# A stack of four conditional residual layers: who issues the DMA transposes, and who the adapter loads

## The chip, the core and the metric

One core of a Trainium2 chip runs the whole program. The metric is the device time of one execution in microseconds (us).

## What is computed

The input x is 64 sequences of 64 rows and 1024 columns, in float32. Four layers follow, each added to its input:

```python
x = x + einsum('bct,bcd->bdt', x, W0[cond])                    # layer 0: a 64x64 matrix chosen per sequence
x = x + x @ W1.T + 0.5 * (x @ A1[label]) @ B1.T                # layer 1: one weight, low-rank part by label
x = x + einsum('bsi,boi->bso', x, W2[cond])                    # layer 2: a 1024x1024 weight ("adapter") of 16, by sequence
x = x + x @ W3.T + 2 * (top-2 gated low-rank part of 8 experts) # layer 3
```

The three 1024x1024 products are made in float16 with scaled high and low parts: high times high, high times low and low times high are summed.

## The kernel before

**Tiles.** Two sequences make a tile of 128 rows, so there are 32 tiles. The sequences are sorted by adapter first, so that an adapter is loaded once: the first ahead of the loop, the other 15 as "first adapters" of a tile each (N_1 is 1; no tile in this data has a second new one, N_2 is always 0).

**Steps.** Step t of the loop (t from 2 to 30; tile 31 has a step of its own behind the loop) does on TensorE: layer 1 of tile t, layer 3 of tile t-1, layer 2 of tile t. In layer 1 the transposes of tile t-1's x3 stand between the two halves of the product (`transposes(2, t-1)`, L1105). In layer 3 the gated low-rank part comes last: TensorE transposes it into psU (L1181), ScalarE copies it to hgT (`copy_hgT`, L506), and TensorE multiplies it (L1134) before layer 2 (L1227) begins. Every engine runs its own instructions strictly in the written order, and the engines meet at semaphores.

**Splitting.** Each of x1, x2 and x3 of a tile is split in the one buffer `parts`: VectorE finds the rows' maxima and a scale, ScalarE writes the high part (`high_part`, L471), VectorE the low part (L748). x1 and x2 are then transposed by a DMA from `parts` to x1T or x2T (`transpose_parts`, L497), and that DMA is issued by ScalarE. x3 is transposed by TensorE.

**Adapters.** `raw` holds one adapter in float32, in four chunks of 1 MB. SyncE loads them in `load_adapter` (L317), each chunk once both splits of the old one are done. ScalarE takes the maximum of each chunk ("bounds", L434; output goes to x1T or x3T, which are free then), VectorE joins them (L643), GpSimd takes the maximum over the partitions (L405), VectorE makes the scale, and the two engines write the high (L427) and the low part (L680). In VectorE's program the low part of x3 (L748) stands behind that scale.

**ScalarE's order in a step.** High part of x2 (L471), then `gate_exp` (L511, waits for top_ready from VectorE), transpose of x2, `copy_hgT`, high part of x1 of tile t+1, two bounds, transpose of x1, two bounds, high part of x3, three high parts of the adapter, copies of x3T. What an If or an address needs is read from the table `ctl` in SBUF by the engine's sequencer (`value_load`: TENSOR_LOAD and two register instructions).

Of the kernel before, what the change touches and what calls it, by code (L numbers as in the profile page):

```python
# [23 lines left out]
WCHUNK = 2048  # L24


def cond_stack_kernel(nc, x, ids, W0, W1, A1, B1, W2, W3, A3, B3, shape_consts, out):
# [11 lines left out]
    NT = B * C // P  # L39
# [13 lines left out]
    with ExitStack() as ctx:  # L53
# [6 lines left out]
        def sem(name):  # L60
            return ctx.enter_context(nc.semaphore(name))
# [5 lines left out]
        raw = sb("raw", [P, WN], F32)  # L67
# [113 lines left out]
        def over_w3(place):  # L181
# [45 lines left out]
        top_ready, exp_ready, hg_ready, hgT_copied = (  # L227
            sem(n) for n in ("top_ready", "exp_ready", "hg_ready", "hgT_copied"))
        out_ready = sem("out_ready")
        scale_chain = [sem(f"scale{n}_chain") for n in (1, 2, 3)]  # L230
        unscale_chain = sem("unscale_chain")
        unscale_ready = [sem(f"unscale{n}_ready") for n in (1, 2, 3)]
# [17 lines left out]
        def split_before(prior):  # L250

            return prior * NCHUNK + NCHUNK
# [19 lines left out]
        def xT_of(n, u):  # L272

            return xT[0] if n == 2 and is_last(u) else xT[n]
# [20 lines left out]
        @block.sync  # L295
        def _(sp):
            def load_x(u, batch_of):

                if not (isinstance(u, int) and u == 0):
                    sp.wait_ge(x_ready[0], u)  # L300
                for h in range(2):
                    b = batch_of(h)
                    rows = slice(h * C, h * C + C)
                    sp.dma_start(xin[rows, :], x[bass.ds(b, 1)].rearrange("b c d -> (b c) d")
                                 ).then_inc(x_loaded, 16)

            def load_w0(u, adapter_of):
                for h in range(2):
                    rows = slice(h * C, h * C + C)
                    sp.dma_start(w0[rows, rows], W0[bass.ds(adapter_of(h), 1)].rearrange("a c d -> (a c) d")  # L310
                                 ).then_inc(w0_loaded, 16)

            def tile_loads(u):
                load_x(u, lambda h: sp.value_load(batch[0:1, bass.ds(2 * u + h, 1)], min_val=0, max_val=B - 1))
                load_w0(u, lambda h: sp.value_load(w0id[0:1, bass.ds(2 * u + h, 1)], min_val=0, max_val=W2.shape[0] - 1))

            def load_adapter(u, which):  # L317

                flag, r, ad = ((N_1, R_1, AD_1), (N_2, R_2, AD_2))[which]
                n = sp.value_load(ctl[0:1, flag, bass.ds(u, 1)], min_val=0, max_val=1)  # L320
                prior = sp.value_load(ctl[0:1, r, bass.ds(u, 1)], min_val=0, max_val=W2.shape[0] - 1)
                a = sp.value_load(ctl[0:1, ad, bass.ds(u, 1)], min_val=0, max_val=W2.shape[0] - 1)
                with sp.If(n > 0):
                    for c in range(NCHUNK):
                        cols = slice(c * WCHUNK, c * WCHUNK + WCHUNK)

                        sp.wait_ge(whi_ready, split_before(prior) - NCHUNK + c + 1)
                        sp.wait_ge(wlo_ready, split_before(prior) - NCHUNK + c + 1)
                        sp.dma_start(raw[:, cols], W2[bass.ds(a, 1)].rearrange("a p n -> (a p) n")[:, cols]
                                     ).then_inc(raw_loaded[c], 16)  # L330

            def load_first_adapter():
                a = sp.value_load(ctl[0:1, AD_1, 0:1], min_val=0, max_val=W2.shape[0] - 1)
                for c in range(NCHUNK):
                    cols = slice(c * WCHUNK, c * WCHUNK + WCHUNK)
                    sp.dma_start(raw[:, cols], W2[bass.ds(a, 1)].rearrange("a p n -> (a p) n")[:, cols]
                                 ).then_inc(raw_loaded[c], 16)

            def load_w3():
                for c in range(NCHUNK):  # L340
                    cols = slice(c * WCHUNK, c * WCHUNK + WCHUNK)

# [40 lines left out]
            load_adapter(2, 0)  # L383
            store(0)
            with sp.Fori(2, NT - 1) as t:
                tile_loads(t + 1)
                load_adapter(t, 1)
                load_adapter(t + 1, 0)
                store(t - 1)
            load_adapter(NT - 1, 1)  # L390
            store(NT - 2)
            store(NT - 1)

            sp.wait_ge(stored, 32 * NT)
# [28 lines left out]
        def _(act):  # L423
# [64 lines left out]
                act.wait_ge(xT_done[n], u + 1)  # L488
                nc.scalar.copy(xT[n][:, HI], psT[:, HI]).then_inc(xT_ready[n], 8)

            def transpose_parts(n, u):

                act.wait_ge(lo_ready[n], u + 1)

                nc.scalar.copy(waited[:, :], onecol[:, :])
                act.drain()
                act.dma_start(xT_of(n, u)[:, :, :, :].rearrange("p a k n -> p (a k) n"),  # L497
                              parts[:, :, :].rearrange("p a n -> p (a n)"), transpose=True).then_inc(xT_ready[n], 16)

            def copy_lowT(u):  # L500
                act.wait_ge(lowT_done, u + 1)
# [70 lines left out]

            high_part(1, 1)
            gate_exp(0)
            transpose_parts(1, 1)
            copy_hgT(0)
            high_part(0, 2)
            transpose_parts(0, 2)

            act.wait_ge(fixed_lo, SMALL_CHUNKS + NCHUNK)  # L580

            def tile_end(t, n, prior, slot, unbounded):

                with act.If(n > 0):

                    act.wait_ge(l3_done, t)
                    bound_adapter(prior, over_x3T, unbounded)
# [8 lines left out]
            tile_end(1, n, prior, slot, range(NCHUNK))  # L596

            def tile_step(t, last):
                n, prior, slot = new_adapter(act, t, 0)
                with act.If(n > 0):  # L600
                    high_adapter(prior, slot, [3])
                high_part(1, t)
                second = has_second(act, t)
                if not last:
                    n, prior, slot = new_adapter(act, t + 1, 0)
                gate_exp(t - 1)
                transpose_parts(1, t)
                second_adapter(t, second)
                if last:
                    copy_hgT(t - 1)  # L610
                    high_part(2, t)
                    copy_transposed(2, t)
                    return
                copy_hgT(t - 1)
                high_part(0, t + 1)
                with act.If(n > 0):
                    bound_adapter(prior, over_x1T, [0, 1])
                transpose_parts(0, t + 1)
                tile_end(t, n, prior, slot, [2, 3])

            with act.Fori(2, NT - 1) as t:
                tile_step(t, False)
# [771 lines left out]
```

## Time and profile before

| | |
|---|---|
| median of 3 runs | 1403.8 us (1402.22 to 1408.68) |
| profiled execution | 1400.58 us, span of its instructions 1398.1 us |
| mean granted TensorE clock | 0.98 of full speed |
| TensorE matmuls busy | 1287.8 us (92%) |
| VectorE, ScalarE, GpSimd busy | 792.0, 495.9, 9.4 us |
| bytes moved by DMA | 144.63 MB, mean 103 GB/s |

Busy is what the engine executes; register, branch and DMA-issuing instructions are not in it. A share of 92% says that TensorE sets the time nearly everywhere, so that every microsecond for which it waits is added to the total.

### The profile page before, as it was taken

The page shows a single profiled execution, that of the slowest core. Times are in us where ns is not written, and L with a number is a line of the kernel's source. Part 1 is how long each engine was busy: PE and PEld are TensorE (multiplying, and loading weights), DVE is VectorE, ACT ScalarE, POOL GpSimd, SP SyncE. Part 2 cuts the span into 40 slices and gives each one's busy share as a digit, 9 for nine tenths or more (in the row PEclk, how much of TensorE's full clock was granted, in tenths as well). Part 3 has the DMA queues.
Part 4 walks back from the last instruction along what each step waited for, and adds up shares of the span by engine and source line. Part 5 has one row for each costly group of instructions (what it writes and reads, how often), then busy time and mean ns, then how long its engine had stood idle before and what let it go on. Part 6 is the DMA issues. An engine that isn't in the chain of part 4 may idle for free.

```text
span 1398.1 us, 25168 instructions
## 1 busy us (share of the span) xinstructions
PE 1287.8 (92%) x7415; PEld 671.5 (48%) x7416; DVE 792.0 (57%) x1735; ACT 495.9 (35%) x544; POOL 9.4 (1%) x36
## 2 busy tenths in 40 slices
PE   3689999998999998899988999998989998989977
PEld 2345444554544554455444544554545554545534
DVE  5874467445547555564755647545547456556452
ACT  5751444115133124523545233115143124152331
POOL 0000000000000000000000000000000000000000
PEclk8799999999999999999999999999999999999989
DMA  7505360252352244426453361252442242532501
GB/s 285 188 1 173 72 181 19 57 181 46 100 142 45 57 155 136 91 61 181 135 150 77 65 177 36 49 172 46 137 105 60 53 153 43 174 61 62 164 16 31
DMA packets 153669, 144.63 MB, mean 103 GB/s; under 512 B 135632, under 2 KB 135760, under 8 KB 144432
## 3 DMA queue, kind: packets, MB, share of 16 engines
q1 hardware_dynamic: 26768, 112.36, 25.6%
q10 hardware_dynamic: 126880, 31.99, 13.1%
q8 instruction: 13, 0.21, 0.1%
q14 instruction: 8, 0.07, 0.0%
HBM read 95.57 MB, written 16.78 MB: 80 GB/s over the span
## 4 chain that ended last, share of the span: by engine, by line
issue 84%; PE 8%; POOLq 5%; DVE 1%; DMA 1%; ACT 0%; POOL 0%; SPq 0%; DVEq 0%; ACTq 0%
PE psY L1120 4%; PE psZ L1227 2%; POOLq L259 1%; POOLq L260 1%; POOLq L258 1%; POOLq L263 1%; PE psS L1112 1%; DMA x1T<-parts 1%; PE psT L1105 0%; PE psY L1134 0%; DMA x2T<-parts 0%; POOLq L415 0%; ACT x1T L434 0%; PE psZ L1079 0%; POOLq L404 0%
## 5 line engine op out<-in xcount | busy, mean ns | idle before, releaser
L1120 PE MATMUL psY<-w,x1T 128*128 128x512 f16 x1584 | 362.0, 384 | 0.0
L1120 PE MATMUL psY<-w,x3T 128*128 128x512 f16 x1488 | 331.3, 379 | 0.9 <-DVE xs L763 0.9
L1227 PE MATMUL psZ<-w,x2T 128*128 128x512 f16 x1296 | 286.2, 381 | 1.7 <-DMA x2T<-parts 1.7
L1120 PEld LDWEIGHTS psY<-w,x1T 128*128 128x128 f16 x1584 | 154.5, 99 | 172.0 <-issue 8.3
L471 ACT ACTIVATE parts<-xs,scale 128x1024 f16<-128x1024 f32 x96 | 110.2, 1148 | 354.5 <-DVE scale L719 354.5
L1120 PEld LDWEIGHTS psY<-w,x3T 128*128 128x128 f16 x1488 | 145.5, 98 | 179.8 <-issue 13.7
L1227 PEld LDWEIGHTS psZ<-w,x2T 128*128 128x128 f16 x1296 | 125.2, 98 | 157.0 <-issue 11.6
L776 DVE SCALAR_TENSOR_TENSOR xs<-psZ,unscale,xs 128x1024 f32<-128x1024 f32 x32 | 41.1, 1284 | 241.1 <-PE psZ L1227 167.2
L748 DVE SCALAR_TENSOR_TENSOR parts<-xs,scale,parts 128x1024 f16<-128x1024 f32 x96 | 123.0, 1281 | 75.2 <-ACT parts L471 75.2
L427 ACT ACTIVATE w<-raw,wscale 128x2048 f32 (+1 forms) x64 | 124.7, 1995 | 96.6 <-DVE wscale L654 74.2
L680 DVE SCALAR_TENSOR_TENSOR w<-raw,wscale,w 128x2048 f32 (+1 forms) x64 | 147.8, 2348 | 14.6 <-issue 14.6
L714 DVE TENSOR_REDUCE rowmax<-xs 128x1 f32<-128x1024 f32 x96 | 117.1, 1220 | 2.8
L763 DVE SCALAR_TENSOR_TENSOR xs<-psY,unscale,xs 128x1024 f32<-128x1024 f32 x32 | 41.0, 1281 | 104.7 <-PE psY L1134 104.7
L1112 PE MATMUL psS<-a,x1T 128*128 128x160 f16 (+1 forms) x792 | 64.2, 241 | 34.1 <-DMA x1T<-parts 31.1
L434 ACT ACTIVATE x3T<-raw 128x2048 bf16<-128x2048 f32 x30 | 57.3, 1910 | 66.5 <-issue 66.0
L1112 PEld LDWEIGHTS psS<-a,x1T 128*128 128x128 f16 x792 | 58.5, 102 | 46.3 <-issue 40.4
L1105 PE MATMUL psT<-identh,parts 128*128 128x128 f16 x560 | 39.5, 227 | 33.0 <-DVE parts L748 25.3
L1079 PE MATMUL psZ<-xs,w 128*128 128x512 f32 x128 | 63.6, 620 | 1.1 <-DMA w<-in_W 1.1
L506 ACT CAST hgT<-psU 128x256 fp32r<-128x256 f32 x32 | 11.9, 372 | 146.5 <-PE psU L1181 146.5
L434 ACT ACTIVATE x1T<-raw 128x2048 bf16<-128x2048 f32 x30 | 57.1, 1904 | 0.5
L1105 PEld LDWEIGHTS psT<-identh,parts 128*128 128x128 f16 x560 | 34.9, 102 | 44.6 <-issue 40.8
L1134 PE MATMUL psY<-b,hgT 128*128 128x512 f32 x192 | 55.9, 426 | 0.0
(155 smaller groups left out, 846.1 us busy)
## 6 DMA issues: line engine op xcount, KB each, us to landing
raw<-in_W SPq DMA_DIRECT2D x64, 1024.0 KB, 6.6
xs<-in_x SPq DMA_DIRECT2D x64, 256.0 KB, 3.8
out<-xs SPq DMA_DIRECT2D x64, 256.0 KB, 3.2
w<-in_W SPq DMA_DIRECT2D x8, 1024.0 KB, 8.0
w<-in_W SPq DMA_DIRECT2D x64, 16.0 KB, 2.4
w<-in_A SPq DMA_DIRECT2D x1, 640.0 KB, 3.8
w<-in_A SPq DMA_DIRECT2D x1, 544.0 KB, 11.7
x3T<-in_B SPq DMA_DIRECT2D x1, 512.0 KB, 10.5
```

The lines of the kernel that those rows point to most:

```text
L427: nc.scalar.activation(dst(at, m), src[:, at:m], ACT.Copy, scale=scale_ap).then_inc(done, 1)
L434: nc.scalar.activation(over[:, 0:m - at], src[:, at:m], ACT.Abs, accum_out=partmax[:, column:column + 1]).then_inc(partmax_ready, adds)
L471: nc.scalar.activation(parts[:, HI, :], (x1, x2, x3_of(u))[n], ACT.Copy, scale=scale[:, n:n + 1]).then_inc(hi_ready[n], 1)
L680: nc.vector.scalar_tensor_tensor(out=lo(c, m), in0=src[:, c:m], scalar=scale_ap, in1=hi(c, m), op0=ALU.mult, op1=ALU.subtract).then_inc(lo ...
L714: nc.vector.tensor_reduce(rowmax[:, n:n + 1], src, X, ALU.max, apply_absolute_value=True).then_inc(scale_chain[n], 1)
L748: nc.vector.scalar_tensor_tensor(out=parts[:, LO, :], in0=src, scalar=scale[:, n:n + 1], in1=parts[:, HI, :], op0=ALU.mult, op1=ALU.subtra ...
L1079: last = nc.tensor.matmul(psZ[:, cols], w0[:, :], xin[:, cols], start=True, stop=True)
L1105: last = nc.tensor.transpose(psT[:, part, k, :], parts[:, part, k * P:k * P + P], identh[:, :])
L1112: last = nc.tensor.matmul(psS[:, 0:n], xt[:, xp, k, :], w[:, wp, k * n:k * n + n], start=(k == 0 and i == 0), stop=(k == K - 1 and i == 2))
L1120: nc.tensor.matmul(psY[:, n * BANK:n * BANK + BANK], xt[:, xp, k, :], w[:, wp, k * D + n * BANK:k * D + n * BANK + BANK], start=(k == 0 an ...
L1134: last = nc.tensor.matmul(psY[:, n * BANK:n * BANK + BANK], lhsT, b[:, n * BANK:n * BANK + BANK], start=False, stop=(i == len(terms) - 1))
L1227: last = nc.tensor.matmul(psZ[:, cols], xT[1][:, xp, k, :], weights2(v, wp, k, n), start=start, stop=stop)
```

## The change

SyncE now issues the DMA transposes of the loop and ScalarE the loads of the adapters. The copy and the drain ahead of a transpose go. ScalarE's `load_adapter` stands behind `gate_exp`: once for a second adapter of tile t, once for the first of tile t+1 where tile t has no second, and once more, behind `second_adapter`, where it has. All four bounds are taken in `tile_end`, behind the wait for l3_done.

```diff
@@ SyncE
-            def load_adapter(u, which):
-                ... (three value_loads)
-                with sp.If(n > 0):
-                    for c in range(NCHUNK):
-                        sp.wait_ge(whi_ready, split_before(prior) - NCHUNK + c + 1)
-                        sp.wait_ge(wlo_ready, split_before(prior) - NCHUNK + c + 1)
-                        sp.dma_start(raw[:, cols], W2[...][:, cols]).then_inc(raw_loaded[c], 16)
+            def transpose_parts(n, u):
+                sp.wait_ge(hi_ready[n], u + 1)
+                sp.wait_ge(lo_ready[n], u + 1)
+                sp.sem_inc(transpose_due, 1)
+                sp.dma_start(xT_of(n, u)[...], parts[...], transpose=True).then_inc(xT_ready[n], 16)
             with sp.Fori(2, NT - 1) as t:
                 tile_loads(t + 1)
-                load_adapter(t, 1)
-                load_adapter(t + 1, 0)
+                transpose_parts(1, t)
+                transpose_parts(0, t + 1)
                 store(t - 1)
@@ ScalarE
-            def transpose_parts(n, u):
-                act.wait_ge(lo_ready[n], u + 1)
-                nc.scalar.copy(waited[:, :], onecol[:, :])
-                act.drain()
-                act.dma_start(xT_of(n, u)[...], parts[...], transpose=True).then_inc(xT_ready[n], 16)
+            def load_adapter(u, which, wanted=lambda n, second: n > 0):
+                flag, r, ad = ((N_1, R_1, AD_1), (N_2, R_2, AD_2))[which]
+                n = act.value_load(ctl[0:1, flag, bass.ds(u, 1)], ...)
+                prior = act.value_load(ctl[0:1, r, bass.ds(u, 1)], ...)
+                a = act.value_load(ctl[0:1, ad, bass.ds(u, 1)], ...)
+                second = has_second(act, u if which else u - 1)
+                with act.If(wanted(n, second)):
+                    for c in range(NCHUNK):
+                        act.wait_ge(whi_ready, split_before(prior) - NCHUNK + c + 1)
+                        act.wait_ge(wlo_ready, split_before(prior) - NCHUNK + c + 1)
+                        act.dma_start(raw[:, cols], W2[...][:, cols]).then_inc(raw_loaded[c], 16)
             def tile_step(t, last):
                 gate_exp(t - 1)
-                transpose_parts(1, t)
+                load_adapter(t, 1)
+                if not last:
+                    load_adapter(t + 1, 0, lambda n, second: n > second)
                 second_adapter(t, second)
+                if not last:
+                    load_adapter(t + 1, 0, lambda n, second: n + second > 1)
                 copy_hgT(t - 1)
                 high_part(0, t + 1)
-                with act.If(n > 0):
-                    bound_adapter(prior, over_x1T, [0, 1])
-                transpose_parts(0, t + 1)
-                tile_end(t, n, prior, slot, [2, 3])
+                tile_end(t, n, prior, slot)
```

ScalarE's program in the loop, between the exponential of the gates and the copy of the gated part. Before, where no second adapter is taken (the branch goes past the rows left out):

```order
L511 ACTIVATE g<-top8,nmax 128x1 [waits top_ready]
L495 COPY waited<-onecol 128x1 [waits lo2_ready]
L497 DMA_TRANSPOSE x2T<-parts 128x16x128
L514 COMPARE_AND_BRANCH
...
L506 CAST hgT<-psU 128x256 [waits hgT_done]
```

Now, the first and the second of three such blocks; TENSOR_LOAD and "ISA x2" are one value_load, and the branch goes past the four loads where none is wanted:

```order
L513 ACTIVATE g<-top8,nmax 128x1 [waits top_ready]
L489 TENSOR_LOAD ctl
L489 ISA x2
L490 ISA
L490 TENSOR_LOAD ctl
L490 ISA x2
...
L264 TENSOR_LOAD ctl
L264 ISA x2
L493 COMPARE_AND_BRANCH
L497 ISA
L499 ISA [waits wlo_ready,whi_ready]
L499 DMA raw<-in_W2 128x2048
```

The third block stands directly ahead of the copy:

```order
L264 TENSOR_LOAD ctl
L264 ISA x2
L493 REGISTER_ALU
L493 COMPARE_AND_BRANCH
...
L508 CAST hgT<-psU 128x256 [waits hgT_done]
```

Where one DMA issue and one branch stood between L511 and L506, twelve value_loads and four branches stand now, with the issues of four 1 MB loads where tile t+1 brings a new adapter.

SyncE's program in the loop, behind the loads of w0. Before (one of two such blocks, then the store):

```order
L322 TENSOR_LOAD ctl
L322 ISA x2
L323 COMPARE_AND_BRANCH
L327 ISA
L329 ISA [waits wlo_ready,whi_ready]
L329 DMA raw<-in_W 128x2048
...
L351 ISA [waits out_ready]
L351 TENSOR_LOAD batch
L351 ISA x2
L352 ISA
L352 DMA out<-xs 64x1024
```

Now:

```order
L323 DMA_TRANSPOSE x2T<-parts 128x16x128 [waits hi2_ready,lo2_ready]
L320 REGISTER_ALU
L323 DMA_TRANSPOSE x1T<-parts 128x16x128 [waits hi1_ready,lo1_ready]
L345 ISA [waits out_ready]
L345 TENSOR_LOAD batch
L345 ISA x2
L346 ISA
L346 DMA out<-xs 64x1024
```

Both transposes of a step stand ahead of the store of tile t-1 on SyncE, and each waits there only for its own two parts.

## Rows read from the trace of the kernel before

**Rows 1.** Waits, whole span: who waited for what, us in total, times, longest

```profile
PE psS L1112 <- DMA x1T<-parts: 31.1, 15, 3.3
PE psT L1105 <- DVE parts L748: 25.3, 14, 2.7
DVE wmax L643 <- ACT x3T L434: 2.8, 4, 1.0
```

**Rows 2.** Busy time by engine, three steps: start:end, length, busy (instructions), clock, DMA

```profile
483.36:522.41 39.05, 39.05 (x225) 20.54 (x224) 18.82 (x47) 7.55 (x11) 0.00 (x0) 1.00 0.53 162
522.41:567.24 44.83, 41.08 (x225) 20.74 (x224) 27.34 (x56) 20.99 (x23) 0.60 (x2) 0.96 0.51 141
318.35:361.68 43.33, 39.62 (x225) 20.30 (x224) 27.24 (x56) 19.82 (x21) 0.60 (x2) 1.00 0.28 49
```

**Rows 3.** Timeline of the step from 522.41, after layer 2: start, length, engine, [idle before]

```profile
534.41 1.83 PE L1112 MATMUL psS<-a,x1T 128*128 128x160 f16 x24 [1.47 <-DMA x1T<-parts]
...
536.08 5.34 PE L1120 MATMUL psY<-w,x1T 128*128 128x512 f16 x24
...
543.71 1.06 PE L1105 MATMUL psT<-identh,parts 128*128 128x128 f16 x16 [2.29 <-DVE parts L748]
```

**Rows 4.** Timeline of ScalarE, 510.3 to 524

```profile
510.43 1.15 ACT L471 ACTIVATE parts<-xs,scale 128x1024 f16<-128x1024 f32 x1 [4.51 <-DVE scale L719]
513.78 0.29 ACT L511 ACTIVATE g<-top,nmax 128x1 f32<-128x1 f32 x1 [2.21 <-DVE nmax L818]
...
519.91 0.37 ACT L506 CAST hgT<-psU 128x256 fp32r<-128x256 f32 x1 [5.75 <-PE psU L1181]
```

**Rows 5.** Timeline of TensorE, 518 to 533

```profile
520.81 1.75 PE L1134 MATMUL psY<-b,hgT 128*128 128x512 f32 x6
522.41 10.53 PE L1227 MATMUL psZ<-w,x2T 128*128 128x512 f16 x48
```

**Rows 6.** value_loads on ScalarE, 510.3 to 513: durations (ns), first and last start

```profile
L263 ACTq TENSOR_LOAD <-ctl x1: 274/274/274, 510.5 to 510.5; - x1
...
L260 ACTq TENSOR_LOAD <-ctl x1: 275/275/275, 512.3 to 512.3; - x1
```

**Rows 7.** The same, whole span

```profile
L258 ACTq TENSOR_LOAD <-ctl x60: 272/279/1990, 116.9 to 1342.2; - x60
...
L260 ACTq TENSOR_LOAD <-ctl x60: 273/276/282, 119.7 to 1343.3; - x60
```

**Rows 8.** Timeline of SyncE, 492 to 502: loads of w0 and of an adapter

```profile
492.85 1.76 SPq L310 DMA_DIRECT2D w<-in_W  x2
499.15 2.29 SPq L329 DMA_DIRECT2D raw<-in_W  x4
```

**Rows 9.** Timelines of three steps whose own tile brought a new adapter

```profile
355.72 0.29 ACT L511 ACTIVATE g<-top,nmax 128x1 f32<-128x1 f32 x1 [3.78 <-DVE nmax L818]
...
360.08 1.29 PE L1134 MATMUL psY<-b,hgT 128*128 128x512 f32 x4
...
560.18 0.29 ACT L511 ACTIVATE g<-top,nmax 128x1 f32<-128x1 f32 x1 [3.78 <-DVE nmax L818]
...
565.64 1.75 PE L1134 MATMUL psY<-b,hgT 128*128 128x512 f32 x6
...
687.82 0.29 ACT L511 ACTIVATE g<-top,nmax 128x1 f32<-128x1 f32 x1 [3.77 <-DVE nmax L818]
...
692.20 1.75 PE L1134 MATMUL psY<-b,hgT 128*128 128x512 f32 x6
```

**Rows 10.** Last step with a new adapter: timeline, and clock in the stretch behind it

```profile
1334.15 1.87 PE L1105 MATMUL psT<-identh,parts 128*128 128x128 f16 x16 [3.24 <-issue]
...
1334.15:1340.50 6.35, 6.34 (x29) 3.37 (x30) 5.79 (x8) 6.24 (x5) 0.00 (x0) 0.54 0.02 4
```

**Rows 11.** The instructions on x1T: issue to landing of its transposes; a bound's length

```profile
L434 ACT ACTIVATE x1T<-raw x30: 1892/1906/1911, 149.8 to 1314.0; 128x2048 bf16<-128x2048 f32 x30
...
DMA to landing us min/median/max: 4.3/6.9/10.3
```

More of the change, by code:

```diff
@@ L229, in cond_stack_kernel @@
         out_ready = sem("out_ready")
+        transpose_due = sem("transpose_due")
         scale_chain = [sem(f"scale{n}_chain") for n in (1, 2, 3)]
@@ L315, in tile_loads @@
                 load_w0(u, lambda h: sp.value_load(w0id[0:1, bass.ds(2 * u + h, 1)], min_val=0, max_val=W2.shape[0] - 1))
-            def load_adapter(u, which):
[L319 to L322, printed above, removed]
-                with sp.If(n > 0):
-                    for c in range(NCHUNK):
-                        cols = slice(c * WCHUNK, c * WCHUNK + WCHUNK)
-                        sp.wait_ge(whi_ready, split_before(prior) - NCHUNK + c + 1)
-                        sp.wait_ge(wlo_ready, split_before(prior) - NCHUNK + c + 1)
-                        sp.dma_start(raw[:, cols], W2[bass.ds(a, 1)].rearrange("a p n -> (a p) n")[:, cols]
-                                     ).then_inc(raw_loaded[c], 16)
+            def transpose_parts(n, u):
+                sp.wait_ge(hi_ready[n], u + 1)
+                sp.wait_ge(lo_ready[n], u + 1)
+                sp.sem_inc(transpose_due, 1)
+                sp.dma_start(xT_of(n, u)[:, :, :, :].rearrange("p a k n -> p (a k) n"),
+                             parts[:, :, :].rearrange("p a n -> p (a n)"), transpose=True).then_inc(xT_ready[n], 16)
             def load_first_adapter():
@@ L382, in _ @@
             tile_loads(2)
-            load_adapter(2, 0)
+            transpose_parts(1, 1)
+            transpose_parts(0, 2)
             store(0)
@@ L386, in _ @@
                 tile_loads(t + 1)
[L387 to L388 removed]
+                transpose_parts(1, t)
+                transpose_parts(0, t + 1)
                 store(t - 1)
[L390 removed]
+            transpose_parts(1, NT - 1)
             store(NT - 2)
@@ L489, in copy_high_transposed @@
                 nc.scalar.copy(xT[n][:, HI], psT[:, HI]).then_inc(xT_ready[n], 8)
-            def transpose_parts(n, u):
-                act.wait_ge(lo_ready[n], u + 1)
-                nc.scalar.copy(waited[:, :], onecol[:, :])
-                act.drain()
-                act.dma_start(xT_of(n, u)[:, :, :, :].rearrange("p a k n -> p (a k) n"),
-                              parts[:, :, :].rearrange("p a n -> p (a n)"), transpose=True).then_inc(xT_ready[n], 16)
+            def load_adapter(u, which, wanted=lambda n, second: n > 0):
+                flag, r, ad = ((N_1, R_1, AD_1), (N_2, R_2, AD_2))[which]
+                n = act.value_load(ctl[0:1, flag, bass.ds(u, 1)], min_val=0, max_val=1)
+                prior = act.value_load(ctl[0:1, r, bass.ds(u, 1)], min_val=0, max_val=W2.shape[0] - 1)
+                a = act.value_load(ctl[0:1, ad, bass.ds(u, 1)], min_val=0, max_val=W2.shape[0] - 1)
+                second = has_second(act, u if which else u - 1)
+                with act.If(wanted(n, second)):
+                    for c in range(NCHUNK):
+                        cols = slice(c * WCHUNK, c * WCHUNK + WCHUNK)
+                        act.wait_ge(whi_ready, split_before(prior) - NCHUNK + c + 1)
+                        act.wait_ge(wlo_ready, split_before(prior) - NCHUNK + c + 1)
+                        act.dma_start(raw[:, cols], W2[bass.ds(a, 1)].rearrange("a p n -> (a p) n")[:, cols]
+                                     ).then_inc(raw_loaded[c], 16)
             def copy_lowT(u):
@@ L574, in _, with tile_end @@
             gate_exp(0)
-            transpose_parts(1, 1)
+            load_adapter(2, 0)
             copy_hgT(0)
             high_part(0, 2)
-            transpose_parts(0, 2)
             act.wait_ge(fixed_lo, SMALL_CHUNKS + NCHUNK)
-            def tile_end(t, n, prior, slot, unbounded):
+            def tile_end(t, n, prior, slot):
                 with act.If(n > 0):
                     act.wait_ge(l3_done, t)
-                    bound_adapter(prior, over_x3T, unbounded)
+                    bound_adapter(prior, over_x3T)
                 high_part(2, t)
@@ L595, in _ @@
             n, prior, slot = new_adapter(act, 2, 0)
-            tile_end(1, n, prior, slot, range(NCHUNK))
+            tile_end(1, n, prior, slot)
             def tile_step(t, last):
```

## The prediction

> **What bounds the kernel now.** I read the page first, then the waits, the busy time step by step, and last the timelines of single steps. TensorE is busy 92% of the span, so a saving counts only where TensorE waits. In a step without a new adapter it never does: 39.05 us long, 39.05 busy [rows 2]. A step in front of a tile with a new adapter takes 43.33 us, or 44.83 where the granted clock falls to half speed (1.2 of 2.4 GHz) for a while [rows 2]; the difference of 1.5 us is what such a fall costs. TensorE waits there in two places, in 15 steps: for the DMA transpose of x1T, 31.1 us in all, and for the low part of x3, 25.3 us [rows 1].
>
> The two waits are not independent. In the step from 522.41, TensorE ends layer 2 at 532.94 (522.41 + 10.53) [rows 5]; from there a chain runs: VectorE makes x3 and joins the bounds, GpSimd takes the maximum over the partitions, then come the scale and the low part of x3, and TensorE's transposes start at 543.71 [rows 3]. That is 10.8 us, whatever TensorE does meanwhile, and it has only 1.83 + 5.34 us of matmuls to fill it. The waits of 1.47 and 2.29 us add up to what is left. If x1T came in time, the first would be gone and the second would be 3.8 us. The last adapter shows it: its transposes of x3 start after one wait of 3.24 us, and the clock falls to 0.54 over the stretch behind [rows 10].
>
> **What the change removes.** ScalarE loses the issues of the transposes and two bounds ahead of that of x1. x1T then lands in time, and by the sum above that alone gains nothing. Where ScalarE came late with the bounds the gain is real: 2.8 us in all [rows 1]. x2T is issued a little over 1 us earlier, behind it nobody waits but in the last step (some 1.5 us; I leave it out).
>
> The four bounds now stand in one row behind l3_done. Each is 1.9 us [rows 11] and about 0.2 for its read-out, together 8.4 us; they run beside layer 2 (10.53 us, [rows 5]) and the making of x3 behind it. So they cost nothing; if the loads landed more than 2 us later than l3_done allows, the join of the bounds would be late, and the 10.8 us chain with it.
>
> **What it adds on ScalarE.** This is the term that decides. Behind `gate_exp` the sequencer now executes twelve value_loads, four branches (one with a drain) and, ahead of a new adapter, four DMA issues, and only then reaches `copy_hgT`. Nothing of it can be done earlier: ScalarE sat idle for 4.51 us until L471 started at 510.43, and the value_loads that stand behind it start at 510.5 [rows 4, 6]. The sequencer doesn't pass a waiting instruction.
>
> The Trainium skill ("Perfetto Trace Analysis", the section on DVE and Act engine instructions) says that such an instruction is pushed into a wait queue and the sequencer goes on to the next one. By that rule the value_loads would run under the waits ahead and cost nothing; the row of 510.5 speaks against it here.
>
> Price of a value_load: 0.6 us from L263 to L260 (three in 1.8 us, [rows 6]), 0.55 where no register instruction stands ahead (two in 1.1, [rows 7]). The program has seven or eight of the cheap kind: about 6.6 us. Branches and the drain I put at 0.25 us each, 1.25 in all. That makes 7.85 us. Bounds: twelve cheap ones and no branch are 6.4; SyncE took 4.54 us, from 494.61 to 499.15, for six value_loads and two branches [rows 8], which makes 9.1 for twelve. The four loads' issues: no load is issued by ScalarE before; SyncE's four take 2.29 us plus the registers around them [rows 8], and I take 2.67 in all. Below that I see nothing; the dearest ScalarE issue that isn't crowded is a transpose, and twice the price is my upper end.
>
> **When the copy is needed.** TensorE wants hgT at 520.81 [rows 5], 7.03 us behind gate_exp's start at 513.78 [rows 4]. The copy takes 0.37 [rows 4]. So gate_exp + 7.85 + 0.37 + 0.05 for the semaphore is 8.27: TensorE stops 1.25 us. Ahead of a new adapter it is 10.94, a stop of 3.9 us. In a step whose own tile brought an adapter, gate_exp comes later, because VectorE's last low part stands ahead of it: 4.36, 5.46 and 4.38 us ahead of the need [rows 9], so 3.9 us without a load, and 5.5 to 6.6 with one.
>
> Counting the 29 steps of the loop by the order of the loads in the trace: 4 plain ones, 11 ahead of a new adapter, 10 behind one, 4 both. 4 x 1.25 + 11 x 3.9 + 10 x 3.9 + 4 x 6.2 = 5 + 43 + 39 + 25 = 112 us. The last step has four value_loads only and keeps its slack. Behind each stop is layer 2, which TensorE fills alone, so all of it lengthens the step.
>
> **The clock.** 25 stops last 3.9 us or more, some 3.5 of them visible as idle since the modelled matmul ends overlap it. The nearest row is the 3.24 us wait behind which the clock fell [rows 10]; I take a fall at each: 25 x 1.5 = 37 us. The single wait of 3.5 to 3.8 us ahead of the transposes of x3 does the same in all 15 steps. Step by step the granted clock fell there in 5 of the 15 so far ([rows 2] has one of either kind): ten more falls. They slow layer 1, not VectorE, so gate_exp comes 1.1 us earlier against TensorE (5.46 for 4.36, [rows 9]): net 0.4 each, 4 us.
>
> **The new places of the DMAs.** SyncE issues x1T's transpose when the low part is done, now about 527.4 in this step (the copy at 524.3, then 3 us for both parts as before), needed at 532.94 + 3.9 = 536.8. It lands 4.3 to 10.3 us behind its issue [rows 11]: in time but at the very worst. The loads start about 5 us behind gate_exp, when x2T's transpose, issued 6 us earlier, has landed, and are all down some 12 us later, ahead of the last bound. The store now waits on SyncE behind x1T's issue; it lands near the end of layer 2, where it also landed before. I price all three at nothing, and up to 3 us in each of 15 steps for the upper end.
>
> One more rule of the Trainium skill ("DMA: Bandwidth & Descriptors", "Issuing engines are not separate DMA queues") says that issuing from another engine saves only the sequencer's time, usually small beside the transfer. By that alone the change would be worth next to nothing. Here it is the sequencer's time that is on the path.
>
> **Sum.** 112 + 37 + 4 - 3 = 150 us on the profiled execution's 1400.6 gives 1551; its time lies 3 us under the median of the runs, which is inside what runs differ by. I forecast 1550 us.
>
> **Rivals.**
> - *Stops without clock falls* (0.17): the step of 43.33 us waited about as long as that of 44.83 in all and kept its clock [rows 2], so these stops may not bring a fall each. 1400.6 + 112 - 3 = 1510 us.
> - *Later still* (0.13): loads, transpose and store get in each other's way on the DMA engines, or an issue on ScalarE costs twice. The transpose's spread of 4.3 to 10.3 us speaks for it, the time left against it. 3 us in 15 steps: 1595 us.
> - *Cheaper reads* (0.06): value_loads at 0.53 us and nearly free branches, falls in half the stops; 29 x 1.45 = 42 us less, and 19: 1490 us.
> - *Nothing is gained or lost* (0.05): the sequencer does run ahead of waiting instructions, so that the copy starts at its old time, and x1T's wait only moves to x3's transposes: 1400 us. This is what the wait queue of the Trainium skill's page ("Perfetto Trace Analysis", named above) would make of it. The start at 510.5 [rows 6] speaks against it.
> - *Faster* (0.04): the copy is in time, and the chain over GpSimd shrinks by what ScalarE gains, so that the 31.1 us at x1T go and nothing takes their place: 1370 us. It decides at the point where copy_hgT starts less than 7.0 - 0.4 us behind gate_exp, 4.0 in the steps behind a new adapter; and the 10.8 us chain, which starts at layer 2's end and not at ScalarE, speaks against it.
>
> **How the numbers follow.** My forecast has 0.55 and by the bounds of the reads (6.4 to 9.1 us) its own range is 1515 to 1590. Leaving out the last three cases and the far end of the dearer one, the range is 1495 to 1600. A change within 0.5%, 7 us, is about what a measurement of this kernel can't tell from none. Faster 0.04, same 0.05, slower 0.91.
>
> **What the profile should show.** hgT's copy 8 us behind gate_exp in plain steps and 10.5 ahead of an adapter; a new wait of TensorE at L1134 for that copy, 29 times, 100 us or more; no wait for x1T, and some 50 us at the transposes of x3; mean clock near 0.94; plain steps of 40.3 us and steps ahead of an adapter near 50. If the copy starts on time, everything here is wrong; if the waits are there and the clock stays, it is 1510.

## The result, and the profile after

The changed kernel takes 1570.11 us (median of 4 runs, 1568.33 to 1576.65), the kernel before 1404.73 us in the same comparison: the ratio is 1.118, interval 1.116 to 1.1201. The forecast was 1550 us in a range of 1495 to 1600. The profiled execution spans 1569.4 us, 171.3 more than before.

The busy time of TensorE, from the first part of the page of the changed kernel:

```profile
PE 1351.2 (86%) x7415; PEld 698.1 (44%) x7416; DVE 794.0 (51%) x1735; ACT 489.3 (31%) x483; POOL 9.3 (1%) x36
```

The same 7415 matmuls took 1287.8 us before. So 63.4 us of the 171.3 are longer busy time of the same matmuls, at a mean granted clock of 0.936 after 0.98 (some 10 of these are stops that the modelled ends of the matmuls hide, as worked out below), and 107.9 are idle time of TensorE. Where it is idle the waits show (changed kernel, whole span: total, times, longest):

```profile
ACT hgT L508 <- issue: 278.8, 29, 11.3
...
PE psY L1136 <- ACT hgT L508: 107.6, 29, 5.8
...
PE psT L1107 <- DVE parts L750: 56.2, 15, 4.3
...
DVE xs L778 <- DMA out<-xs: 7.6, 1, 7.6
```

The second row is the new wait of TensorE, for the copy of hgT. The first says why the copy is late: ScalarE "waited for nothing", in other words its sequencer was busy, 29 times. The third is the wait for the low part of x3, 25.3 us before; the wait for the DMA on x1T, 31.1 us before [rows 1], is gone. 31.1 + 25.3 = 56.4 became 56.2. The last row is one late store of a tile near the start of the run; the row matters because it stays at one here, and in two experiments it doesn't.

Three steps in a row, from layer 2 to layer 2: start:end, length, busy of TensorE, weight loads, VectorE, ScalarE and GpSimd, clock, DMA (they answer to [rows 2]):

```profile
494.28:536.74 42.46, 40.78 (x272) 21.42 (x272) 18.03 (x46) 6.20 (x8) 0.00 (x0) 0.97 0.24 50
536.74:581.08 44.34, 40.26 (x225) 21.00 (x224) 19.57 (x47) 6.20 (x8) 0.00 (x0) 0.98 0.38 109
581.08:633.63 52.55, 42.87 (x224) 22.24 (x223) 28.43 (x56) 21.88 (x20) 0.60 (x2) 0.92 0.39 122
```

The first has no adapter in it and still takes 42.46 us, 3.3 more than the same step before:

```profile
444.20:483.36 39.16, 39.16 (x273) 21.15 (x272) 19.81 (x47) 7.57 (x11) 0.00 (x0) 1.00 0.25 54
```

The second issues the loads of an adapter; the third splits that adapter and issues the next. What the ends of the three look like on TensorE, and the wait for x3 in the third (start, length, [idle before]):

```profile
535.23 1.66 PE L1136 MATMUL psY<-b,hgT 128*128 128x512 f32 x6 [1.68 <-ACT hgT L508]
...
578.62 2.65 PE L1136 MATMUL psY<-b,hgT 128*128 128x512 f32 x6 [4.08 <-ACT hgT L508]
...
603.06 1.88 PE L1107 MATMUL psT<-identh,parts 128*128 128x128 f16 x16 [3.97 <-DVE parts L750]
...
630.90 2.93 PE L1136 MATMUL psY<-b,hgT 128*128 128x512 f32 x6 [5.71 <-ACT hgT L508]
```

Behind the two long stops the same matmuls are slower: six of L1136 took 1.75 us before [rows 5], here 2.65 and 2.93. Behind the short one of 1.68 us they are not (1.66).

ScalarE ahead of the first of these stops (it answers to [rows 4]), then its reads of `ctl` in this stretch by line, with shortest, median and longest in ns:

```profile
567.16 0.29 ACT L513 ACTIVATE g<-top,nmax 128x1 f32<-128x1 f32 x1 [2.20 <-DVE nmax L820]
573.30 2.23 ACTq L499 DMA_DIRECT2D raw<-in_W  x4
578.20 0.37 ACT L508 CAST hgT<-psU 128x256 fp32r<-128x256 f32 x1 [10.74 <-issue]
```

```profile
L489 ACTq TENSOR_LOAD <-ctl x3: 275/277/278, 567.2 to 575.8; - x3
L490 ACTq TENSOR_LOAD <-ctl x3: 273/277/974, 567.9 to 576.3; - x3
L491 ACTq TENSOR_LOAD <-ctl x3: 276/277/616, 569.2 to 576.9; - x3
```

The copy starts 11.04 us behind the exponential. Two things are to be seen. The first read starts at 567.2, with the exponential and not earlier. And of the three reads of L490 one took 974 ns, of L491 one 616, where the others took 0.28 us. SyncE's queue has this next to it:

```profile
566.36 1.83 SPq L323 DMA_TRANSPOSE x2T<-parts  x1
```

### The profile page after: what moved, and what is told of

Same layout as the page of the kernel before. It is cut to its first block, busy times and chain, and to the rows that moved or that the text cites. A ratio compares the mean times of both kernels' runs of the same rounds, so it can differ in the third digit from the quotient of the medians.

```text
span 1569.4 us, 25593 instructions
## 1 busy us (share of the span) xinstructions
PE 1351.2 (86%) x7415; PEld 698.1 (44%) x7416; DVE 794.0 (51%) x1735; ACT 489.3 (31%) x483; POOL 9.3 (1%) x36
## 4 chain that ended last, share of the span: by engine, by line
issue 86%; PE 6%; POOLq 4%; DVE 1%; ACTq 1%; DMA 0%; ACT 0%; DVEq 0%; POOL 0%; SPq 0%
PE psY L1122 2%; PE psZ L1229 2%; POOLq L260 1%; POOLq L261 1%; POOLq L259 1%; POOLq L264 1%; PE psY L1136 0%; PE psS L1114 0%; DMA x2T<-parts 0%; ACTq L490 0%; POOLq L410 0%; DVE xs L765 0%; DVE rowmax L716 0%; ACTq L491 0%; PE psT L1107 0%
## 5 line engine op out<-in xcount | busy, mean ns | idle before, releaser
L1122 PE MATMUL psY<-w,x1T 128*128 128x512 f16 x1584 | 373.9, 393 | 0.0
L1229 PE MATMUL psZ<-w,x2T 128*128 128x512 f16 x1296 | 304.8, 398 | 1.1 <-issue 1.1
L1122 PEld LDWEIGHTS psY<-w,x1T 128*128 128x128 f16 x1584 | 158.1, 101 | 180.5 <-issue 23.3
L1229 PEld LDWEIGHTS psZ<-w,x2T 128*128 128x128 f16 x1296 | 130.2, 103 | 174.3 <-issue 39.4
L1136 PE MATMUL psY<-b,hgT 128*128 128x512 f32 x192 | 77.7, 560 | 107.6 <-ACT hgT L508 107.6
L429 ACT ACTIVATE x3T<-raw 128x2048 bf16<-128x2048 f32 x60 | 114.6, 1910 | 30.9 <-PE psY L1136 29.5
L1136 PEld LDWEIGHTS psY<-b,hgT 128*128 128x128 f32 x192 | 48.0, 266 | 131.8 <-ACT hgT L508 121.9
L1107 PE MATMUL psT<-identh,parts 128*128 128x128 f16 x560 | 46.3, 249 | 64.3 <-DVE parts L750 56.2
L1107 PEld LDWEIGHTS psT<-identh,parts 128*128 128x128 f16 x560 | 40.6, 113 | 76.2 <-issue 72.6
```

Source lines behind the costliest of these rows:

```text
L429: nc.scalar.activation(over[:, 0:m - at], src[:, at:m], ACT.Abs, accum_out=partmax[:, column:column + 1]).then_inc(partmax_ready, adds)
L1107: last = nc.tensor.transpose(psT[:, part, k, :], parts[:, part, k * P:k * P + P], identh[:, :])
L1122: nc.tensor.matmul(psY[:, n * BANK:n * BANK + BANK], xt[:, xp, k, :], w[:, wp, k * D + n * BANK:k * D + n * BANK + BANK], start=(k == 0 an ...
L1136: last = nc.tensor.matmul(psY[:, n * BANK:n * BANK + BANK], lhsT, b[:, n * BANK:n * BANK + BANK], start=False, stop=(i == len(terms) - 1))
L1229: last = nc.tensor.matmul(psZ[:, cols], xT[1][:, xp, k, :], weights2(v, wp, k, n), start=start, stop=stop)
```

## The experiments

Ratios are to the kernel before, run on the same chip.

**1. The reads alone.** The kernel before, with nothing of the change but the twelve reads, unused, behind the issue of x2T's transpose on ScalarE.

```diff
                 transpose_parts(1, t)
+                if not last:
+                    for _ in range(3):
+                        new_adapter(act, t + 1, 0)
+                        has_second(act, t)
                 second_adapter(t, second)
```

> The kernel before, with twelve value_loads on ScalarE behind the issue of x2T's transpose and ahead of the copy of hgT; nothing they read is used, and no DMA moves. Theory (the sequencer's work behind gate_exp is what costs): the copy starts about 2.2 + 6.6 = 8.8 us behind gate_exp, TensorE stops at L1134 by 2.2 us in the 15 steps whose tile brought no adapter and by 3.6 to 4.9 in the 14 others, some 90 us, and the clock falls behind the longer stops: 1500 to 1530 us. Rival (the cost comes from the DMAs' new places or the bounds): nothing of that is here, 1400 to 1410 us.

Measured: 1579.47 us, ratio 1.124 (1.1221 to 1.1258), clock 0.93. Its waits and ScalarE's timeline:

```profile
PE psY L1138 <- ACT hgT L506: 109.9, 29, 5.8
PE psT L1109 <- DVE parts L752: 49.7, 15, 4.1
```

```profile
529.39 0.29 ACT L511 ACTIVATE g<-top,nmax 128x1 f32<-128x1 f32 x1 [2.21 <-DVE nmax L822]
...
529.81 1.94 ACTq L497 DMA_TRANSPOSE x2T<-parts  x1
539.42 0.37 ACT L506 CAST hgT<-psU 128x256 fp32r<-128x256 f32 x1 [9.66 <-issue]
```

No DMA was moved and no bound, and a loss of the full size is there, 9 us more than in the changed kernel. So the reads alone are enough for it. The two stops are not made up alike: here the issue of x2T's transpose (1.94 us) stands ahead of the reads, in the changed kernel four branches and, in 15 steps, the issues of the loads stand among them. I expected 1500 to 1530 with the copy 8.8 us behind the exponential; it came at 10.0 here (9.7 to 10.7 over the steps), which lengthens all 29 stops, and the time is 49 us above the range.

**2. The loads back on SyncE.** The changed kernel, with `load_adapter` ahead of the transposes on SyncE as it was before. Transposes on SyncE and late bounds remain.

```diff
 SyncE
                 tile_loads(t + 1)
+                load_adapter(t, 1)
+                load_adapter(t + 1, 0)
                 transpose_parts(1, t)
 ScalarE
                 gate_exp(t - 1)
-                load_adapter(t, 1)
-                ... (both blocks of t + 1 too)
                 second_adapter(t, second)
```

> The changed kernel with the adapters' loads back on SyncE, ahead of the two transposes; bounds at the tile's end as in the changed kernel. Theory: no stop at L1136's counterpart for hgT; no wait for x1T; the wait at the transposes of x3 is 3.6 to 3.8 us in all 15 steps in front of a new adapter (about 55 us), with a fall of the clock behind most of them: 1400 to 1415 us. Rival (transposes on SyncE or the bounds in one row cost): clearly above 1430 us. Second rival (the two waits are independent, so x1T's 31 us are gained): about 1370 us.

Measured: 1410.49 us, ratio 1.0039 (1.0025 to 1.0052). There is no wait for hgT and none for a DMA on x1T; this one has taken its place:

```profile
PE psT L1120 <- DVE parts L763: 56.8, 15, 4.5
```

So 160 of the 165 us hang on where the adapters' loads are issued, with the reads and branches that belong to them. The rest of the change is worth 5.3 us, on the slow side: x1T is in time, and TensorE waits the same 56 us one place later. The time is inside the 1400 to 1415 that I expected.

**3. The bounds alone.** The kernel before, with all four bounds in `tile_end`; transposes and loads stay where they were.

```diff
-                with act.If(n > 0):
-                    bound_adapter(prior, over_x1T, [0, 1])
                 transpose_parts(0, t + 1)
-                tile_end(t, n, prior, slot, [2, 3])
+                tile_end(t, n, prior, slot, range(NCHUNK))
```

> The kernel before with the four bounds at the tile's end alone: transposes stay with ScalarE, loads with SyncE. x1T's transpose is then issued 4 us earlier, ahead of the store. Theory (the two waits of TensorE in front of a new adapter are one): the wait for x1T is gone (31.1 us before), the one at x3's transposes grows from 25.3 to about 55 us, falls of the clock come behind most of the 15: 1400 to 1415 us, as with the loads back on SyncE. Rival (x1T's 31 us are gained): about 1375 us.

Measured: 1415.83 us, ratio 1.0069 (1.0056 to 1.0081). Again:

```profile
PE psT L1103 <- DVE parts L746: 56.3, 15, 4.2
```

One wait of 4 us in place of two of 2 costs 10 us, though their sum is the same: the clock went from 0.98 to 0.963. The granted clock is at half speed beside all 15 of these waits (3.7 to 4.2 us each); in the kernel before it was in 5 of the 15 steps. The time is 0.8 us above the range.

**4. One block less.** The changed kernel without the third block, which would fetch the first adapter of tile t+1 behind a second one; this data has no such tile.

```diff
                 second_adapter(t, second)
-                if not last:
-                    load_adapter(t + 1, 0, lambda n, second: n + second > 1)
```

> The changed kernel without the third block of value_loads behind second_adapter (it would load the next tile's adapter where the tile has a second new one, which this data never has). It takes away 4 value_loads and a branch, 2.3 us by the changed kernel's trace. Theory: the copy starts 6.3 us behind gate_exp without a load and 8.8 with one; no stop in the 4 plain steps, 1.3 us in 10, 2.2 in 11, some 3.8 in 4, 50 us in all in place of 118, with falls of the clock behind the 4 only: 1465 to 1490 us. Rival (the loads' and transposes' new places cost): less than 30 us under the changed kernel.

Measured: 1501.21 us, ratio 1.0684 (1.0668 to 1.0699), 69 us for four reads and a branch per step. Waits, and from one step SyncE's queue and VectorE's making of x3:

```profile
DVE xs L776 <- DMA out<-xs: 139.6, 14, 10.7
...
PE psT L1105 <- DVE parts L748: 81.2, 15, 6.7
...
PE psY L1134 <- ACT hgT L508: 41.2, 25, 3.4
```

```profile
554.67 5.91 SPq L323 DMA_TRANSPOSE x1T<-parts  x1
561.95 1.89 SPq L346 DMA_DIRECT2D out<-xs  x2
```

```profile
566.33 1.28 DVE L776 SCALAR_TENSOR_TENSOR xs<-psZ,unscale,xs 128x1024 f32<-128x1024 f32 x1 [9.85 <-DMA out<-xs]
```

The copy came 6.2 us behind the exponential without loads and 8.7 with them, 2.3 earlier than in the changed kernel, and the stops fell by 66 us, as reckoned. Part of it was given back, so that the time is 11 us above the range. The other part of the 69 us is the clock: the same 7415 matmuls were busy for 1319.3 us, after 1351.2 in the changed kernel. ScalarE's loads now start 2.3 us nearer to x1T's transpose; its issue, with three of the four loads still in flight, held SyncE for 5.91 us, the store behind it landed at 566.3, 2 us after layer 2 had ended (564.3), and VectorE, which waits for that store before it makes x3, came late with the low part: 81.2 us in place of 56.2. This is the third place of the forecast, priced at nothing there; in the changed kernel it is hidden by the very stops that cost so much: there the store of the step at 581 landed at 590.8, ahead of layer 2's end at 592.2.

**5. The loads behind the copy.** The changed kernel, with one block of `load_adapter(t + 1, 0)` behind `copy_hgT` and x1's high part.

```diff
-                if not last:
-                    load_adapter(t + 1, 0, ...)   (both)
                 copy_hgT(t - 1)
                 high_part(0, t + 1)
+                load_adapter(t + 1, 0)
                 tile_end(t, n, prior, slot)
```

> The changed kernel with the load of the next tile's adapter in one block only, behind copy_hgT and the high part of x1, still issued by ScalarE; one block of four value_loads stays ahead of the copy. Theory: the copy starts when the gated transposes are done, so no stop of TensorE for hgT; but the loads land some 4 us later, the bounds end 2 to 4 us late and the wait at x3's transposes grows from 3.8 to about 7 us in 15 steps: 1440 to 1475 us. Rival (loads on ScalarE's queue cost wherever they stand): above 1530 us.

Measured: 1519.45 us, ratio 1.0802 (1.0774 to 1.083). The stops at hgT are gone, but:

```profile
DVE xs L775 <- DMA out<-xs: 249.9, 16, 17.9
ACT x3T L429 <- DMA raw<-in_W: 164.5, 60, 6.5
...
PE psS L1111 <- DMA x1T<-parts: 105.4, 15, 8.6
PE psT L1104 <- DVE parts L747: 41.0, 15, 3.4
```

```profile
557.75 11.88 SPq L323 DMA_TRANSPOSE x1T<-parts  x1
570.82 1.90 SPq L346 DMA_DIRECT2D out<-xs  x2
```

The transpose was issued together with the four 1 MB loads. Its issue lasted 11.88 us, and it landed 16.1 us behind its start, where it takes 4.3 alone. I had expected 1440 to 1475 and late bounds; the bounds did wait (second row), but TensorE waited for x1T first. The rival with above 1530 was not reached either.

**6. Work in the stop.** The changed kernel with 15 matmuls of no use (3.4 us) ahead of the multiplication of hgT.

```diff
+                for _ in range(15):
+                    nc.tensor.matmul(psS[:, :], xT[2][:, HI, 0, :], w3[:, HI, 0:BANK], start=True, stop=True)
                 for n in range(HALVES):
                     low_rank3(v, n)
```

> The changed kernel with fifteen additional matmuls of 512 columns (3.2 us, into a bank of psS that nobody reads) ahead of TensorE's multiplication of the gated part, in every step. They fill the stop and change no wait. If the falls of the clock cost what I say (1.5 us each, most of 25 falls at this place): the idle time at that place drops to under 3 us per step, those falls go, and in spite of up to 1.3 us too much work in the four plain steps the time is 1530 to 1550 us. Rival (the clock costs nothing to speak of, the stops are all): 1570 to 1580 us.

Measured: 1545.33 us, ratio 1.0998 (1.0979 to 1.1016), 25 us less than the changed kernel with 450 matmuls more. This is inside the 1530 to 1550 expected. ScalarE's lateness is unchanged; the clock is 0.969 instead of 0.936:

```profile
ACT hgT L508 <- issue: 279.9, 29, 11.4
...
PE psY L1136 <- ACT hgT L508: 21.1, 15, 2.5
```

The granted clock was at half speed in 20 stretches of the run, 42 in the changed kernel; beside the stops for hgT 2 are left of 23. TensorE's busy time rose by 58.9 us (1351.2 to 1410.1), though the 450 matmuls alone are 102 (30 times 3.40): the others ran 43 us faster.

**7. The reads ahead of the transpose.** As in experiment 1, but between the exponential and x2T's transpose, for a question that the profile raised: why are some reads three times as long? One run.

```diff
                 gate_exp(t - 1)
+                (the twelve reads)
                 transpose_parts(1, t)
```

> The kernel before with the same twelve unused value_loads on ScalarE as in the run with reads only, but between the exponential of the gates and the issue of x2T's transpose, so that no transpose is being issued when they begin. If it is the issue of a DMA transpose that slows the first reads behind it, no read in this place takes over 0.3 us and the transpose is issued 7.3 to 7.9 us behind the exponential (the copy then 1.2 to 1.6 us later still, since the drain and the issue stand behind the reads). If the slow ones come from something else (the first access of that engine to the table, VectorE's chain of small instructions beside it), two of the twelve stay at 0.4 to 1.0 us. Time in either case 1560 to 1600 us.

Measured: 1548.04 us. One stretch of reads, and what stands around it:

```profile
L258 ACTq TENSOR_LOAD <-ctl x3: 284/284/287, 516.1 to 520.4; - x3
L263 ACTq TENSOR_LOAD <-ctl x3: 282/284/284, 517.7 to 522.1; - x3
```

```profile
516.07 0.29 ACT L511 ACTIVATE g<-top,nmax 128x1 f32<-128x1 f32 x1 [2.21 <-DVE nmax L822]
522.60 0.19 ACT L495 COPY waited<-onecol 128x1 f32<-128x1 f32 x1 [6.24 <-issue]
```

Twelve reads in 6.5 us, none slow. Over the whole run 2 of ScalarE's 558 reads took over 0.4 us, in experiment 1 57 of 558, in the changed kernel 62 of 566, all of them during a transpose's issue or within 2.5 us behind it; the 62 of the changed kernel last 50.1 us in all, 32.9 more than as many of 0.277. So the reads' place was as I expected, but the sum was not: the transpose is issued 6.8 us behind the exponential (expected 7.3 to 7.9), and the time is 31 us under experiment 1 and 12 us under the lowest that I expected. A single execution carries that comparison.

**8 and 9. x3 ahead of the adapter.** Can the wait of 56 us be had? VectorE writes x3's low part, and the routed part of layer 1, ahead of the scale of the adapter; once on experiment 2, once on the kernel before.

```diff
                 split_scale(2, t)
-                with dve.If(n > 0):
-                    weight_scale_end(prior, slot)
                 split_low(2, t)
                 make_low(t + 1)
                 with dve.If(n > 0):
+                    weight_scale_end(prior, slot)
                     adapter_low(prior, slot, range(NCHUNK - 1))
```

> Loads back on SyncE, transposes on SyncE, bounds at the end as in e2, and VectorE makes the low part of x3 and of layer 1's low rank ahead of the adapter's scale, so that TensorE's transposes of x3 no longer wait for GpSimd. Theory: neither x1T nor x3 is waited for (56 us and the falls behind them gone); VectorE then comes late with x2 and the gates after it splits the adapter, so a new wait of 1 to 3 us in some 14 steps takes part of it back: 1355 to 1385 us. Rival (the chain over GpSimd isn't what TensorE waits for there): 1405 to 1415 us.

> The kernel before with VectorE's new order alone (x3's low part ahead of the adapter's scale); transposes, loads and bounds as before. Theory: the 25 us at x3's transposes go, the 31 us for x1T stay and are now the wait that counts: 1370 to 1390 us, slower than the kernel that has the transposes on SyncE too. Rival: 1400 to 1410 us.

Measured: 1417.5 us, ratio 1.0089 (1.0074 to 1.0104), and 1410.56 us, ratio 1.0042 (1.0027 to 1.0056). Both missed, by 32 and by 21 us. The wait for x3 is gone in both, and ScalarE is late instead: it writes three quarters of the adapter's high part before it copies lowT. Experiment 8's row, then experiment 9's two:

```profile
PE psY L1148 <- ACT lowT L523: 60.6, 16, 4.2
```

```profile
PE psY L1133 <- ACT lowT L502: 31.5, 15, 4.1
PE psS L1111 <- DMA x1T<-parts: 25.6, 14, 3.5
```

**10. The adapter's split spread out.** On experiment 8: ScalarE writes one quarter, copies x3T and lowT, then writes the others; VectorE writes its quarters one at a time between the parts of the tile, the sum of x1 moves ahead of the last, and SyncE issues the loads behind x2T's transpose.

```diff
 ScalarE, tile_end
-                    high_adapter(prior, slot, [0, 1, 2])
+                    high_adapter(prior, slot, [0])
                 copy_transposed(2, t)
                 copy_lowT(t + 1)
+                with act.If(n > 0):
+                    high_chunks(slot, [1, 2])
 VectorE, tile_step (and adapter_low [0] in tile_end)
-                    adapter_low(prior, slot, [NCHUNK - 1])
+                    adapter_low(prior, slot, [1])
                 split_low(1, t)
+                with dve.If(n > 0):
+                    adapter_low(prior, slot, [2])
                 make_gates(t - 1)
+                if not last:
+                    add_x1(t + 1)
+                with dve.If(n > 0):
+                    adapter_low(prior, slot, [3])
```

> A version made from what the first eight runs showed. From e7: transposes and loads on SyncE, bounds at the end, low part of x3 ahead of the adapter's scale. New: ScalarE writes only the first high part of the adapter ahead of the copies of x3T and lowT, the next two behind them; VectorE spreads the four low parts (one at the tile's end, one behind x2's scale, one behind x2's low part, one behind x1 of the next tile); SyncE issues the load behind x2's transpose where the tile itself brought an adapter. Theory: of the 4 us for which TensorE waited in e7 for lowT behind three high parts, nothing is left, and the falls of the clock with it; a wait of about 1 us for the last low part may come ahead of layer 2: 1345 to 1375 us. Rival (ScalarE and VectorE have no room for it in the step, so a wait of the old length comes back elsewhere): 1400 us or more.

Measured: 1402.19 us, ratio 0.9968 (0.9957 to 0.9979), clock 0.987, the one version that beats the kernel before, by 0.3%; far from the 1345 to 1375 that I expected, and inside the rival's 1400 or more (the wait comes back elsewhere). One step in front of an adapter, and the largest wait:

```profile
522.73:565.36 42.63, 39.69 (x224) 20.36 (x224) 26.18 (x52) 20.52 (x19) 0.60 (x2) 1.00 0.27 57
```

```profile
PE psU L1204 <- DVE hgp L866: 28.0, 15, 6.3
```

The clock is kept (1.00), but now the gates are late, behind the third quarter.

**11. The gates ahead of the third quarter.**

```diff
                 split_low(1, t)
-                with dve.If(n > 0):
-                    adapter_low(prior, slot, [2])
                 make_gates(t - 1)
                 ...
                 with dve.If(n > 0):
-                    adapter_low(prior, slot, [3])
+                    adapter_low(prior, slot, [2, 3])
```

> The interleaved version with one thing moved: VectorE writes the third quarter of the adapter's low part behind the gates and the sum of x1, with the fourth, not ahead of the gates. In the interleaved version TensorE waits 1.5 us for the gated part in 17 steps and each such step takes 42.2 us or more, against 39.05 for a step that waits for nothing. Theory (what is left of the adapter's price is this one stop and the clock's fall behind it): that wait is gone, the steps of 42.3 us come to 39.1 to 40.5, mean clock 0.99 or more, 1402 - 17 x 2 to 3 = 1350 to 1372 us. Rival (the stop only moves on: layer 2 then waits for the low part, or x1's split comes late and with it its transpose): 1390 to 1405 us.

Measured: 1412.92 us, ratio 1.0043 (1.0029 to 1.0057). The mechanism of the rival held, though the time is 8 us above its 1390 to 1405: the wait for the gates is gone but for one, and layer 2 waits for VectorE (this program's L1248). It had been 1.5 us in 15 steps (not 17, as I wrote ahead of the run); the new one is 2.4 to 3.2 us (4.8 in the last step), and the clock is back at 0.969.

```profile
PE psZ L1248 <- DVEq L717: 31.0, 11, 4.8
...
PE psU L1202 <- DVE hgp L866: 4.0, 1, 4.0
```

## Why the forecast came out near, and where it was off

**The mechanism held.** The reads sit between gate_exp and copy_hgT, nothing runs them earlier, and TensorE stops for the copy 29 times. Experiment 1 has the loss without any other part of the change, experiment 2 has the rest without the loss. The sum was 150 us on the profiled execution and 171.3 were measured; the 21 between them stand in the next paragraphs. The first read starts with the instruction ahead of it, at 567.2. By the wait queue of the Trainium skill ("Perfetto Trace Analysis", DVE / Act Engine Instruction) it would have started under the waits ahead; neither kernel's trace shows that on ScalarE. And the rule that issuing from another engine saves only sequencer time, usually small beside the transfer ("DMA: Bandwidth & Descriptors", Issuing engines are not separate DMA queues), of the Trainium skill too, has its exception in experiment 2: 160 us for one sequencer's time, with the same bytes moved.

**The price of the reads was too low.** 7.85 us from gate_exp to the copy was forecast, 8.6 measured in the steps without a load. The slow reads beside the transpose's issue add about 1.06 us a step (32.9 us over 31 steps), so that the rest was put 0.3 too high. The loads' issues were forecast at 2.67, measured 2.45.

**The stops were the term too small.** The visible gaps are 1.65 us in 4 steps, 4.1 in 11, 3.2 in 10 and 5.7 in 4. The modelled ends of the matmuls hide 0.36 us more of each: in the step of 42.46 us L1136 starts 9.07 us behind gate_exp, which less the 7.03 of the forecast is 2.04, and the gap reads 1.68. That makes 2.0, 4.5, 3.6 and 6.1 us, against 1.25, 3.9, 3.9 and 6.2, and 118 us in all against 112. In the steps behind a new adapter the copy is 0.75 us later, but it is also wanted later, 5.4 us behind gate_exp for 4.36, since layer 1 ran at the lower clock and VectorE didn't. The forecast had counted that 1.1 us in its clock term, for ten steps. With these 11 us in the stops, where they belong, it had 101 us of stops, and 118 were measured. The 17 us between them are the 0.75 us of a later copy in 29 steps (22), less the 1.1 us by which four more steps than the forecast's ten wanted it later.

**The clock's term came out about right, though not every stop has a fall.** Booked the same way, the forecast had 35 falls of 1.5 us, 52 in all (it wrote 37 + 4 because it took the 11 us off here). The 171.3 us less 118 leave 53. The granted clock was at half speed in 42 stretches, 9 before; 33 more at 1.5 us are 50. All 15 waits at x3 and the 15 stops of 4.1 us and more have such a stretch beside them. Of the ten stops of 3.2 us two have none, and the four short ones of 1.6 to 1.7 us have none. The clock of 0.97 in the step of 42.46 us is left from the stop of 3.2 us ahead of it: 39.16 + 2.0 would have been 41.2 us. For such steps the forecast had 40.3 and no fall. Experiment 6 shows the term from the other side.

**The two waits were one chain, as forecast.** 31.1 + 25.3 became 56.2 here, 56.8 in experiment 2, 56.3 in experiment 3. The 2.8 us to be gained from late bounds don't show up in any total; with the 17 us of the stops and 1 of the clock that makes the 21.

**Pricing the DMAs' new places at nothing** was right for this kernel only: no x1T and no store but one near the start comes late in it, because layer 2 ends late too. In experiment 4 their places cost 25 us (81.2 for 56.2), in experiment 5 some 90 (105.4 + 41.0 for the 56.8 of experiment 2), without the clock.

What stays open: why a read is slow beside a transpose's issue, and whether a split of the adapter that leaves no engine late can be ordered at all. VectorE is busy 26 us of a 42 us step, and each of the four orders that I tried moved the wait to another of its results or of ScalarE's.

## What to carry to other kernels

Count what a sequencer does, not only what its engine does: twelve register reads cost 6.5 us where the engine's row shows idle time, and it is the first instruction behind them that somebody waits for. Give such reads to a queue with time (experiment 2), or compute the values where the engine waits anyway (which no run here tried), and look at what stands behind a DMA's issue before it is moved next to large loads. One wait in place of two of the same sum isn't free, and a stop's price includes the slower clock behind it.

## What the runs showed of the hardware that I had not expected

- A register read from SBUF on ScalarE takes 0.28 us, but 0.4 to 1.1 us (one of 1.5) during or just behind the issue of a DMA transpose, whether ScalarE issues it (experiment 1) or SyncE does (the changed kernel); with the reads ahead of the transpose, all twelve are at 0.28.
- The issue of a DMA transpose of both parts (128x16x128) holds the queue's engine for 1.7 to 2.9 us in the changed kernel where no adapter load is in flight, and for longer the more of the four 1 MB loads are still in flight: 4.55 us with two (changed kernel, at 581.03), 5.91 with three (experiment 4), 11.88 with all four (experiment 5). What is queued behind it waits as long.
- 3.4 us of useless matmuls in each stop made the program 25 us faster, by a mean clock of 0.969 for 0.936.
